# A graph layer on one Trainium2 core: window loads without a wait each, key/value stage without the bias product, first group prepared beside the key/value turns

## The chip, the cores and the metric

One core of one Trainium2 chip runs the whole program. The metric is the device time of one execution in microseconds, the median of three runs; lower is better.

## What is computed

The input is a matrix x of 3125 rows and 256 columns and a list of 53125 edges, sorted by their target. Cut to what matters:

```
h   = segment_sum((x @ W.T)[src] * norm, dst)        # GCN; norm from the degrees
l   = a*x + (1-a)*(h + b)
q,k,v = split(x @ w_qkv + b_qkv)                     # linear attention over 8 heads of 32
k,v = ln(k), ln(v)                                   # per head
mix = q @ (k.T @ v / N)  -> + x -> @ w1, gelu, @ w2  # small mlp
x1  = x + l + mix ;  x2 = ln(x1)                     # (in the kernel's arrangement)
w   = softmax(x2 @ Wr)                               # router over 8 experts, all computed
y   = sum_e w_e * (relu(bn(relu(bn(x2 @ W1_e)) @ W2_e)) @ Wo_e)
out = x2 + y
```

The layer norms run per row. Matrix products are done in a 32-bit format of TensorE that rounds its operands, so each operand is split into a rounded high part and a low part (the difference), and three products, high by high, high by low and low by high, make one.

## The kernel before

The rows are padded to 28 tiles of 112 rows. Four tiles make a group, and there are seven groups. Each engine has an instruction stream written by hand, and semaphores order the streams; nothing is scheduled by a planner.

**Start, 0 to 76 us.** VectorE builds one-hot rows of the targets chunk by chunk (`one_hots`, L761), 18 chunks, and TensorE multiplies them into the degrees (L1247). From the degrees come the tile borders (`starts`) and a 16-bit table of scaled rows, high and low (`table_high` L534 on ScalarE, L857 on VectorE), which SP writes to memory. GpSimd gathers rows of that table for the edges (L442), eight gathers to a unit, two units to a tile, into the two halves of a buffer `G`; a half is free again when TensorE has used it.

**Key/value turns, 76 to 180 us.** One turn for each tile t: TensorE transposes the normalized rows (L1300), ScalarE copies the transposed tile's high part, VectorE subtracts the low part (`kv_low`, L918), SP writes both to memory for later use (L316). One turn later TensorE projects to keys and values (`kv_project`: a product of a row of ones with the bias `bkvs`, L1309, and six products L1311 to L1313), ScalarE and VectorE normalize, and two turns after that TensorE adds keys by values (L1320). SP loads one window of the edge list in each turn (`load_window`, L297), and waits for that window to have landed before it goes on:

```
for t in range(NT):
    if t + 1 < NT: load_window(t + 1)
    sp.wait_ge(S["xT_lo"], t + 1)
    ... write xT (L316)
    if t + 1 < NT: sp.wait_ge(S["win_in"], (t + 2) * 16)
    ... one expert's weights (L328), turns 1 to 8
```

At six turns, `UNIT_AT`, TensorE also sums one gathered unit by one-hot matrices (`agg`, L1341, eight matmuls).

**First group alone, 181 to 245 us.** After the key/value sums come small products that fold them into the mlp's weight (L1357, L1366), then tile by tile for group 0: own rows added (`agg_own`, L1071), transposed (L1448), `mlp(0)`, `project` (L1483 to L1485), `residual` (L1093), layer norm, `x2_cut` (L1087), then `layer1` of expert 0 (L1392 to L1394), the router and its softmax. In between, ScalarE and VectorE split the expert weights into high and low parts (`weights_high`, L588, and `weights_low`, L1028), all eight before group 0 starts.

**Groups, 245 us to the end.** `group(g, prepare, ahead)` runs the eight experts of group g on TensorE (layer1, layer2 at L1406 to L1412, layer3 at L1424 to L1426), and prepares group g+1 between them; ScalarE evicts (L616, L626), VectorE cuts low parts (`cut_low`, L1055) and adds the experts' outputs (`add_expert`, L1147). Groups 0 to 4 are one hardware loop, the last two are written out.

Of the kernel before, what the change touches and what calls it, by code (L numbers as in the profile page):

```python
# [21 lines left out]
P = 112  # L22
NT = 28
# [14 lines left out]
UNIT_AT = {6: 0, 10: 1, 14: 2, 18: 3, 22: 4, 26: 5}  # L38
KV_TURNS = NT + 3
# [17 lines left out]
def build(nc, x_d, edges_d, wffn_d, bn_d, wsm_d, col_d, row_d, bo_d, out_d):  # L57
# [12 lines left out]
    with ctx:  # L70
# [57 lines left out]
        for k, s in dict(kvn=[P, 2, 514], sq=[P, 512]).items():  # L128
# [3 lines left out]
        bkvs = sb("bkvs", [33, 512], f32r, pro)  # L132
        onesr = sb("onesr", [33, P], f32r, pro)
# [8 lines left out]
            gm=[128, 2, NH2], gb=[33, NH2], bkv=[33, 512], one33=[33, P],  # L142
# [8 lines left out]
        with ExitStack() as raw:  # L151
# [50 lines left out]
            "xs_hi tb_ready tb_out0 tb_out1 tb_out2 tb_out3 tb_out4 tb_out5 tb_out6 own_out win_in idx_ready "  # L202

            "wkv_ready wkv_hi wkv_lo wg_ps wg_ready wrest_hi wrest_lo w_hi w_lo bn_v bn_sd bn_ready rT_ps rT_sb wm_ps wm_hi wm_lo pro_over "

            "tr_ps xT_hi xT_lo xT_out0 xT_out1 xT_out2 xT_out3 kv_ps sq_ready s2_ready sd_ready kn_ready v_added kv_sum kvs_sb "

            "fb_zero fb_link fb_wt fb_idx fb_gath fb_oh fb_mm fb_sum fb_res fb_scaled fb_add fb_over "

            "gath0 gath1 dl_ready unit_done oh_ready agg_evac alo_ready ag_ready "  # L210
# [44 lines left out]

        def mt_of(q, t):
            return B[t % 2][:, 0:2 * P] if alone(q) else MT

        def mp_of(q, t):
            return B[5][:P, 0:D] if alone(q) and t % 2 else MP  # L260
# [11 lines left out]
        def _(sp):  # L272
# [21 lines left out]
            def load_window(t):  # L294

                v = sp.value_load(starts[0:1, ds(t, 1)], min_val=0, max_val=E - WIN)
                sp.dma_start(win[:, ds(t, 1), :, :].rearrange("p o s two -> p o (s two)"),  # L297
                             ef[ds(v * 2, 2 * WIN)].rearrange("(p o k) -> p o k", p=128, o=1))\
                    .then_inc(S["win_in"], 16)
# [11 lines left out]
            sp.wait_ge(S["win_in"], 16)  # L311
            for t in range(NT):
                if t + 1 < NT:
                    load_window(t + 1)
# [3 lines left out]
                if t + 1 < NT:  # L318
                    sp.wait_ge(S["win_in"], (t + 2) * 16)
                if t == 1:  # L320
# [27 lines left out]
            for t in range(2):  # L348
                load_base(t, t % 2)
# [9 lines left out]
            group_loads(0, TG)  # L359
# [21 lines left out]
        def _(pool):  # L381
# [36 lines left out]
            link(pool.memset(T["one33"][:, :], 0.0))  # L418
            for row in (0, 32):
                link(pool.memset(T["one33"][row:row + 1, :], 1.0))  # L420
# [26 lines left out]
            def tile_index(t, k):  # L447
                pool.wait_ge(S["win_in"], (t + 1) * 16)
                pool.tensor_copy(idx[:, k:k + 1, :], win[:, ds(t, 1), :, 0]).then_inc(S["idx_ready"], 1)
# [19 lines left out]
            with pool.If(needed > 0):  # L469
# [15 lines left out]
                pool.wait_ge(S["fb_add"], 16)  # L485
            pool.sem_inc(S["fb_over"], 1)
# [11 lines left out]
        def _(act):  # L498
# [19 lines left out]
            act.wait_ge(S["wkv_ready"], 2)  # L518
            act.activation(wkv[:, 0, :, :], wsm[:, :, O_KV:O_KV + 512], ACT.Copy).then_inc(S["wkv_hi"], 1)
            act.activation(T["sq"][0:33, :].bitcast(f32r), T["bkv"][:, :], ACT.Copy).then_inc(S["wkv_hi"], 1)  # L520
            act.activation(bkvs[0:32, :], T["bkv"][0:32, :], ACT.Copy).then_inc(S["wkv_hi"], 1)
            act.activation(onesr[:, :], T["one33"][:, :], ACT.Copy).then_inc(S["wkv_hi"], 1)
# [19 lines left out]
            def kv_high(t, k, i):  # L542
# [4 lines left out]
                act.activation(xT[:, k, 0, :, :], TRP[k % 2][:, 0:2 * P].rearrange("p (c n) -> p c n", c=2), ACT.Copy)\  # L547
                    .then_inc(S["xT_hi"], 1)
# [12 lines left out]
            def kv_turn(t):  # L561
                if 2 <= t < NT + 2:
                    kv_deviation(t - 2)
                if t < NT:
                    kv_high(t, t % XT, t // XT)
                if 1 <= t < NT + 1:
                    kv_square(t - 1, (t - 1) % XT)
# [8 lines left out]
            for t in range(NT + 2):  # L576
                kv_turn(t)
                if UNIT_AT.get(t, 0) % 2:
                    agg_low(UNIT_AT[t] // 2)

            act.wait_ge(S["wg_ready"], 2)
            for w, o, m in ((wgT, O_WT, D), (w2s, O_W2, D), (wrs, O_WR, EXP)):
                act.activation(w[:, 0, :, :], wsm[:, :, o:o + m], ACT.Copy).then_inc(S["wrest_hi"], 1)
# [11 lines left out]
            for e in range(4):  # L595
                weights_high(e)

            act.wait_ge(S["wm_ps"], 1)
            for c in range(2):
                act.activation(wms[:, 0, c, :], KVP[c][:, 0:D], ACT.Copy).then_inc(S["wm_hi"], 1)  # L600
            act.sem_inc(S["pro_over"], 1)
# [63 lines left out]
            agg_high(0, 0)  # L665
            mlp(0)
            agg_low(TG - 1)
# [14 lines left out]
            def group(g, prepare, ahead):  # L682
# [8 lines left out]
                for e in range(1, EXP - 1):  # L691
# [33 lines left out]
            with act.Fori(0, NG - 2) as g:  # L725
# [6 lines left out]
        def _(dve):  # L732
# [81 lines left out]
            for c in range(2):  # L814
# [6 lines left out]
                else:  # L821
                    ins.then_inc(S["wkv_ready"], 1)
                one_hots(9 + c)
            brow_v = T["rowv"][0:33, R_BKV:R_BKV + 512].rearrange("p (h d) -> p h d", d=HC)
            link(dve.reduce_sum(T["gb"][:, :], brow_v, axis=AX))
            link(dve.tensor_scalar(T["gb"][:, :], T["gb"][:, :], -1.0 / HC, None, ALU.mult))
            dve.tensor_tensor(T["bkv"][:, :].rearrange("p (h d) -> p h d", d=HC), brow_v, bc_in(T["gb"][:, :], HC),
                              ALU.add).then_inc(S["wkv_ready"], 1)
            for c in range(11, NCH):
# [32 lines left out]
            for n_pair in range(NT // 2):  # L862
# [7 lines left out]
            dve.wait_ge(S["wkv_hi"], 4)  # L870
            dve.tensor_tensor(wkv[:, 1, :, :], wsm[:, :, O_KV:O_KV + 512], wkv[:, 0, :, :].bitcast(f32), ALU.subtract)\
                .then_inc(S["wkv_lo"], 1)
            dve.tensor_tensor(bkvs[32:33, :], T["bkv"][32:33, :], T["sq"][32:33, :], ALU.subtract)\
# [41 lines left out]

            def kv_low(t, k):
                dve.wait_ge(S["xT_hi"], t + 1)
                dve.tensor_tensor(xT[:, k, 1, :, :], TRP[k % 2][:, 0:2 * P].rearrange("p (c n) -> p c n", c=2),  # L918
                                  xT[:, k, 0, :, :].bitcast(f32), ALU.subtract).then_inc(S["xT_lo"], 1)
# [26 lines left out]
            def kv_turn(t):  # L946
                if 2 <= t < NT + 2:
                    kv_norm(t - 2, t % XT)
                if t < NT:
                    kv_low(t, t % XT)  # L950
                if 1 <= t < NT + 1:
                    kv_squares(t - 1)
                if 2 <= t < NT + 2:
                    v_add(t - 2, t % XT, LAST if t - 2 == NT - 1 else P)

            def one_hot(t, half):

                if half == 0:
                    dve.wait_ge(S["win_in"], t * 16 + 16)
# [17 lines left out]
            for t in range(NT + 2):  # L977
                kv_turn(t)
                if t == 8:
# [5 lines left out]
                    dve.tensor_tensor(bnbi[:, :, :, :], T["bntmp"][:, :, :, :], bnv[:, :, 2, :, :], ALU.add)                        .then_inc(S["bn_ready"], 1)  # L985
                if t in UNIT_AT:
                    u = UNIT_AT[t]
                    one_hot(u // 2 + 1, u % 2)
                    if u % 2:
                        agg_sum(u // 2, ags[:, u // 2, :])  # L990

            dve.wait_ge(S["wg_ps"], 1)
# [615 lines left out]
```

## Time and profile before

| | |
|---|---|
| median of 3 runs (range) | 879.43 us (879.31 to 881.04) |
| the profiled execution | 882.8 us |
| its span in the trace | 881.0 us |
| mean granted TensorE clock over the span | 0.958 |
| TensorE busy | 788.3 us, 89% |
| VectorE, ScalarE, GpSimd busy | 503.3, 441.7, 498.3 us |

TensorE is busy all the time from about 282 us to the end. Before that its busy share in the page's slices of 22 us goes from 1 to 9 tenths, and the granted clock stands at 7 or 8 tenths in seven of the first 13. The profiled execution is 3.4 us above the median.

### The profile page before, as it was taken

To read this page: it belongs to the slowest core of one execution; us is meant where nothing else is said; L and a number is where in the kernel's file an instruction comes from. 1 tells how busy PE (TensorE), PEld (TensorE's weight loads), DVE (VectorE), ACT (ScalarE), POOL (GpSimd) and SP (SyncE) were. 2 spreads that over 40 slices of the span, in tenths; PEclk is the share of its full clock that TensorE was granted. 3 is DMA by queue.
4 is the path that set the end of the run, shared out by engine and by line. 5 is a ranking of instruction groups with operands and counts; after the bars stand their busy time and mean duration, and the time that the engine had idled before them with its cause. 6 is when DMAs were issued, how large, how long until landed. Compare 5 with 4: busy or idle time off the path is not lost.

```text
span 881.0 us, 13970 instructions
## 1 busy us (share of the span) xinstructions
PE 788.3 (89%) x4528; PEld 703.4 (80%) x4528; DVE 503.3 (57%) x1081; ACT 441.7 (50%) x718; POOL 498.3 (57%) x514
## 2 busy tenths in 40 slices
PE   1475969956879999999999999999999999999996
PEld 1363747745658999899989998999899999988895
DVE  6987746875453556555645564556545544554444
ACT  2864323344534555554656455555555545463652
POOL 4213734656577777777767777677767766400000
PEclk9999978977788999999999999999999999999999
DMA  9647864643333343433343334333433333200000
GB/s 245 191 146 232 272 220 141 180 138 113 100 111 101 112 117 112 141 105 105 102 145 115 106 106 149 107 106 102 153 113 100 111 104 97 82 1 22 1 1 22
DMA packets 56421, 104.06 MB, mean 118 GB/s; under 512 B 13669, under 2 KB 39877, under 8 KB 56258
## 3 DMA queue, kind: packets, MB, share of 16 engines
q0 software_dynamic: 22400, 61.96, 24.4%
q1 hardware_dynamic: 33986, 41.66, 15.0%
q8 instruction: 19, 0.31, 0.1%
q14 instruction: 16, 0.13, 0.0%
HBM read 84.31 MB, written 19.27 MB: 118 GB/s over the span
## 4 chain that ended last, share of the span: by engine, by line
PE 78%; DVE 9%; DMA 7%; issue 2%; ACT 1%; SPq 1%; POOL 1%; DVEq 0%; ACTq 0%; POOLq 0%
PE bank L1341 12%; PE bank L1424 6%; PE bank L1426 6%; PE bank L1425 6%; PE bank L1392 5%; PE bank L1406 5%; PE bank L1394 5%; PE bank L1393 5%; PE bank L1407 5%; PE bank L1412 5%; DMA win<-edges_in 4%; DVE one L761 3%; PE bank L1507 2%; PE bank L1483 1%; PE bank L1485 1%
## 5 line engine op out<-in xcount | busy, mean ns | idle before, releaser
L442 POOL DMA_INDIRECT G<-table_d,idx x448 | 472.4, 1055 | 199.6 <-issue 173.9
L616 ACT ACTIVATE t<-bank,bnbi,bnsc 128x448 f32<-128x448 f32 x224 | 156.2, 723 | 164.1 <-PE bank L1412 82.1
L1055 DVE TENSOR_TENSOR h<-t,h 128x896 fp32r<-128x896 f32 x112 | 121.7, 1092 | 192.7 <-ACT h L626 192.7
L626 ACT ACTIVATE h<-t 128x896 fp32r<-128x896 f32 x112 | 105.6, 949 | 67.5 <-PE bank L1426 67.3
L1424 PE MATMUL bank<-whi,h 128*112 128x256 f32 x448 | 128.7, 287 | 3.7 <-DVE acc L1147 3.7
L1425 PE MATMUL bank<-wlo,h 128*112 128x256 f32 x448 | 127.1, 284 | 0.0
L1426 PE MATMUL bank<-whi,h 128*112 128x256 f32 x448 | 126.8, 283 | 0.0
L1341 PE MATMUL bank<-G,oh 128*112 128x512 f16 x448 | 118.9, 411 | 3.0 <-DMA G<-table_d,idx 3.0
L1341 PEld LDWEIGHTS bank<-G,oh 128*112 128x112 f16 x448 | 101.9, 284 | 8.4 <-issue 5.1
L1392 PE MATMUL bank<-x2T,whi 128*128 128x448 f32 x224 | 90.6, 404 | 0.9 <-DVE x2T L1087 0.9
L1147 DVE SCALAR_TENSOR_TENSOR acc<-bank,wn,acc 112x256 f32<-112x256 f32 x196 | 81.7, 476 | 6.2 <-PE bank L1426 6.2
L1406 PE MATMUL bank<-h,whi 128*128 128x448 f32 x224 | 84.3, 377 | 0.0
L1394 PE MATMUL bank<-x2T,wlo 128*128 128x448 f32 x224 | 83.3, 372 | 0.0
L1424 PEld LDWEIGHTS bank<-whi,h 128*112 128x112 f32 x448 | 79.4, 177 | 4.6 <-issue 4.3
L1393 PE MATMUL bank<-x2T,whi 128*128 128x448 f32 x224 | 83.1, 371 | 0.0
L1407 PE MATMUL bank<-h,wlo 128*128 128x448 f32 x224 | 82.3, 368 | 0.0
L1425 PEld LDWEIGHTS bank<-wlo,h 128*112 128x112 f32 x448 | 79.7, 178 | 0.5
L1426 PEld LDWEIGHTS bank<-whi,h 128*112 128x112 f32 x448 | 79.8, 178 | 0.0
L1412 PE MATMUL bank<-h,whi 128*128 128x448 f32 x224 | 55.0, 367 | 0.0
L1247 PE MATMUL bank<-one 125*112 125x112 f16 x216 | 24.6, 304 | 33.7 <-DVE one L761 33.3
L1247 PEld LDWEIGHTS bank<-one 125*112 125x112 f16 x216 | 21.5, 209 | 36.7 <-DVE one L761 36.7
L1392 PEld LDWEIGHTS bank<-x2T,whi 128*128 128x128 f32 x224 | 43.1, 193 | 7.0 <-issue 2.7
(229 smaller groups left out, 1319.0 us busy)
## 6 DMA issues: line engine op xcount, KB each, us to landing
G<-table_d,idx POOLq DMA_INDIRECT x448
xnT_d<-xT SPq DMA_DIRECT2D x28, 224.0 KB, 2.8
xg<-xnT_d SPq DMA_DIRECT2D x7, 896.0 KB, 5.4
wraw<-wffn_in SPq DMA_DIRECT2D x8, 768.0 KB, 5.7
x_all<-x_in SPq DMA_DIRECT2D x4, 784.0 KB, 12.7
self_d<-xn SPq DMA_DIRECT2D x4, 784.0 KB, 4.6
base_d<-x_all POOLq DMA_DIRECT2D x4, 784.0 KB, 5.1
table_d<-tb SPq DMA_DIRECT2D x14, 224.0 KB, 3.0
```

The source lines that it names most:

```text
L442: pool.indirect_dma_start(G[:, u, s, :], None, table_d, bass.IndirectOffsetOnAxis(ap=idx[:, k, u * US + s:u * US + s + 1], axis=0),).then_ ...
L616: act.activation(buf[:, c, :], banks[c][:, 0:GN], ACT.Relu, bias=bnbi[:, l, e, c:c + 1], scale=bnsc[:, l, e, c:c + 1]).then_inc(S[name + " ...
L1055: dve.tensor_tensor(hi[:, 1, :, :], buf[:, :, :], hi[:, 0, :, :].bitcast(f32), ALU.subtract)\
L1341: ins = pe.matmul(AGG[:P, :], oh[:, half, :, s], G[:, half, s, :], start=half == 0 and s == 0, stop=half == 1 and s == US - 1)
L1392: pe.matmul(H1P[c][:, 0:GN], whi[:, e, 0, k, w], x2T[:, 0, k, :], start=k == 0, stop=False)
L1393: pe.matmul(H1P[c][:, 0:GN], whi[:, e, 0, k, w], x2T[:, 1, k, :], start=False, stop=False)
L1394: ins = pe.matmul(H1P[c][:, 0:GN], wlo[:, e, 0, k, w], x2T[:, 0, k, :], start=False, stop=k == 1)
L1406: pe.matmul(H2P[c][:, 0:GN], whi[:, e, 1, k, w], h1[:, 0, k, :], start=k == 0, stop=False)
L1407: pe.matmul(H2P[c][:, 0:GN], wlo[:, e, 1, k, w], h1[:, 0, k, :], start=False, stop=False)
L1424: pe.matmul(YP[t], h2[:, 0, k, w], whi[:, e, 2, k, :], start=k == 0, stop=False)
L1425: pe.matmul(YP[t], h2[:, 0, k, w], wlo[:, e, 2, k, :], start=False, stop=False)
L1426: ins = pe.matmul(YP[t], h2[:, 1, k, w], whi[:, e, 2, k, :], start=False, stop=k == 1)
```

## The change

- SP loads two windows in a turn, and waits for none of them; the first four have a semaphore each, the others one in common. Expert weights are loaded in every second turn from turn 2, and the base rows of the first four tiles at turn 7.
- The bias product of the projection goes. The bias, centred and less the weights' column sums, is added to the weights before they are split (column sums on TensorE after one-hot chunk 11, three operations on VectorE), and 1 is added to each transposed row.
- The low part of the transposed tile is made in PSUM: TensorE subtracts the high part with a negative identity (`kv_rest`), and ScalarE copies what is left. The projection runs two turns behind the transpose, the sum four.
- A seventh unit is summed at turn 30. Small preparations of weights move from the end of the stage into turns 4, 9, 13, 15 and 17. Own rows are scaled by ScalarE in the first two turns.
- Transposes and projections of the first group's aggregated rows run beside the small products after the sums, in the buffers of `h2` and of the output banks.
- The weights of experts 3 to 7 are split in group 0, which is written out for that: `weights_high(e+2)` on ScalarE and `weights_low(e+2)` on VectorE in iteration e.

```
@@ SP
-            sp.wait_ge(S["win_in"], 16)
             for t in range(NT):
-                if t + 1 < NT:
-                    load_window(t + 1)
+                for w in (2 * t + 1, 2 * t + 2):
+                    if w < NT:
+                        load_window(w)
...
-                if t + 1 < NT:
-                    sp.wait_ge(S["win_in"], (t + 2) * 16)
...
-                if 1 <= t < 1 + EXP:
-                    e = t - 1
+                if t >= 2 and t % 2 == 0 and t < 2 + 2 * EXP:
+                    e = t // 2 - 1
                     sp.dma_start(wraw[:, e, :, :, :], wffn_d[:, e, :, :, :]).then_inc(S[f"w_in{e}"], 16)
+                if t == 7:
+
+                    for i in range(TG):
+                        sp.dma_start(bs[:, i % 2, i // 2, :], base_d[i * P:i * P + P, :]).then_inc(S[f"bs_in{i % 2}"], 16)
@@ ACT
+            def kv_low(t, k):
+                act.wait_ge(S["lo_ps"], t + 1)
+                act.activation(xT[:, k, 1, :, :], TRP[k % 2][:, 0:2 * P].rearrange("p (c n) -> p c n", c=2), ACT.Identity,
+                               bias=onec[:, :]).then_inc(S["xT_lo"], 1)
...
             for t in range(TG):
-                if t < TG - 1:
-                    agg_high(0, t + 1)
                 deviation(0, t)
                 norm(0, t)
-                weights_high(t + 4)
+                if t == 0:
+                    weights_high(2)
...
+                    if first and e + 2 < EXP:
+                        weights_high(e + 2)
                     expert_relu(1, g, e)
@@ DVE
+            one_hots(11)
+            one_hots(12)
+            dve.wait_ge(S["wkv_cs"], 1)
+            link(dve.scalar_tensor_tensor(out=T["bkv"][:, :], in0=KVP[0][:, :], scalar=-1.0, in1=T["bkv"][:, :],
+                                          op0=ALU.mult, op1=ALU.add))
+            for c in range(2):
+                wv = wsm[:, c, O_KV:O_KV + 512]
+                dve.scalar_tensor_tensor(out=wv, in0=T["bkv"][:, :], scalar=1.0 / D, in1=wv, op0=ALU.mult, op1=ALU.add)\
+                    .then_inc(S["wkv_ready"], 1)
+            for c in range(13, NCH):
                 one_hots(c)
...
                     cut_low("l2", g, e)
+                    if first and e + 2 < EXP:
+                        weights_low(e + 2)
                     if prepare and e in (1, 3, 5):
                         agg_cut(q, e // 2 + 1)
                     add_expert(g, e - 1)
@@ PE
+                if c == 11:
+                    pe.wait_ge(S["consts"], CONSTS)
+                    pe.wait_ge(S["wkv_ready"], 1)
+                    for k in range(2):
+                        ins = pe.matmul(KVP[0][:, :], T["ones"][:, :], wsm[:, k, O_KV:O_KV + 512], start=k == 0, stop=k == 1)
+                    ins.then_inc(S["wkv_cs"], 1)
...
+            def kv_rest(t, k):
+                pe.wait_ge(S["xT_hi"], t + 1)
...
+                for c in range(2):
+                    ins = pe.matmul(TRP[k % 2][:, c * P:c * P + P], negI[:, :], xT[:, k, 0, c, :], start=False, stop=c == 1,
+                                    skip_group_check=True)
+                ins.then_inc(S["lo_ps"], 1)
...
-                pe.matmul(out, onesr[:, :], bkvs[:, :], start=True, stop=False)
...
+            transpose_first(0)
+            transpose_first(1)
             pe.wait_ge(S["kvs_sb"], 1)
...
+            for t in range(TG - 1):
+                pe.wait_ge(S["mt_lo"], t + 1)
+                project_first(t, 0, h2, wgT)
+            transpose_first(TG - 1)
...
-            agg_transpose(0, 0)
             mlp(0)
-            agg(TG - 1, 1)
-            for t in range(TG):
-                project(0, t)
-                if t < TG - 1:
-                    agg_transpose(0, t + 1)
-            agg(TG, 0)
+            pe.wait_ge(S["mt_lo"], TG)
+            project_first(TG - 1, 0, h2, wgT)
+            agg(TG, 0)
+            pe.wait_ge(S["g_lo"], 1)
+            for t in range(TG):
+                project_first(t, 1, gT, w2s).then_inc(S["mp_ps"], 1)
+            agg(TG, 1)
             for t in range(TG):
                 x2_transpose(0, t)
             layer1(0, 0)
             route(0)
-            agg(TG, 1)
...
-            with pe.Fori(0, NG - 2) as g:
+            group(0, True, True)
+            with pe.Fori(1, NG - 2) as g:
```

VectorE's stream from the last one-hot chunks on (`one` is a chunk, `p_bkv` the bias row, `p_deg` the degrees), before:

```order
L825 TENSOR_REDUCE p_gb<-p_rowv 33x16
L826 TENSOR_SCALAR p_gb<-p_gb 33x16
L827 TENSOR_TENSOR p_bkv<-p_rowv,p_gb 33x512
L761 TENSOR_TENSOR one<-iotaC,ab_f 125x2688 x7
L834 TENSOR_SCALAR p_deg<-bank 112x28
```

and now:

```order
L853 TENSOR_REDUCE p_gb<-p_rowv 128x16
L854 TENSOR_SCALAR p_gb<-p_gb 128x16
L855 TENSOR_TENSOR p_bkv<-p_rowv,p_gb 128x512
L789 TENSOR_TENSOR one<-iotaC,ab_f 125x2688 x2
L860 SCALAR_TENSOR_TENSOR p_bkv<-bank,p_bkv 128x512
L864 SCALAR_TENSOR_TENSOR wsm<-p_bkv,wsm 128x512 x2
L789 TENSOR_TENSOR one<-iotaC,ab_f 125x2688 x5
L871 TENSOR_SCALAR p_deg<-bank 112x28
```

Three operations, the first of which reads a result of TensorE, now stand between chunks 12 and 13.

VectorE's stream in group 0, from the end of iteration 2 through iteration 3 (`h` is a cut low part, `wlo` an expert's low weights, `acc` the sum over experts, `aT` the next group's aggregated rows); before, this piece was a part of the loop and had no `wlo` row, and the last three stood ahead of the loop:

```order
L1028 TENSOR_TENSOR wlo<-wraw,whi 128x1536 x3
L1235 UNCONDITIONAL_BRANCH
L1235 ISA
L1081 TENSOR_TENSOR aT<-bank,aT 128x224
L1127 ISA
```

and now, in the group itself:

```order
L1118 TENSOR_TENSOR h<-t,h 128x896
L1078 TENSOR_TENSOR wlo<-wraw,whi 128x1536
L1215 SCALAR_TENSOR_TENSOR acc<-bank,wn,acc 112x256 x4
L995 TENSOR_SCALAR dl<-win,tbase 128x16
L999 TENSOR_TENSOR oh<-iota_rep,dl 128x896
L1170 RECIPROCAL rs<-sd 112x1
L1172 SCALAR_TENSOR_TENSOR nm<-mv,rs 112x1
L1005 SCALAR_TENSOR_TENSOR ag<-bank,rd,alo 112x256
L1134 SCALAR_TENSOR_TENSOR ag<-bs,ro,ag 112x256
L1118 TENSOR_TENSOR h<-t,h 128x896 x2
```

A low-weights row has moved into each of five iterations, directly behind the second cut.

TensorE's stream of one key/value turn (`xn` the normalized rows, `xT` their transpose, `p_kvn` normalized keys and values), before:

```order
L1300 MATMUL bank<-ident,xn 128x112 x2
L1309 MATMUL bank<-bkvs,onesr 112x512
L1311 MATMUL bank<-wkv,xT 112x512
L1312 MATMUL bank<-wkv,xT 112x512
L1313 MATMUL bank<-wkv,xT 112x512
L1311 MATMUL bank<-wkv,xT 112x512
L1312 MATMUL bank<-wkv,xT 112x512
L1313 MATMUL bank<-wkv,xT 112x512
L1320 MATMUL bank<-p_kvn 128x129 x2
```

and now:

```order
L1368 MATMUL bank<-ident,xn 128x112 x2
L1388 MATMUL bank<-wkv,xT 112x512
L1389 MATMUL bank<-wkv,xT 112x512
L1390 MATMUL bank<-wkv,xT 112x512
L1388 MATMUL bank<-wkv,xT 112x512
L1389 MATMUL bank<-wkv,xT 112x512
L1390 MATMUL bank<-wkv,xT 112x512
L1377 MATMUL bank<-xT,negI 128x112 x2
L1397 MATMUL bank<-p_kvn 128x129 x2
```

The bias product has left the turn, and two products of 112 columns have come in behind the projection.

## Rows read from the trace of the kernel before

**Rows 1.** Windows of the kv stage, all engines (us, busy, clock, DMA share, GB/s):
```profile
79.00:101.00 22.00, 22.00 (x81) 15.55 (x80) 13.10 (x30) 7.01 (x18) 16.47 (x18) 1.00 0.82 258
120.00:138.00 18.00, 14.12 (x42) 10.17 (x41) 7.38 (x17) 3.76 (x10) 2.83 (x3) 0.53 0.51 176
```

**Rows 2.** Waits of the SP queue (us, times, mean us):
```profile
SPq L328 <- DMA win<-edges_in: 26.6, 8, 5.1
```

**Rows 3.** TensorE by line, kv stage (busy, mean ns, idle before):
```profile
L1309 PE MATMUL bank<-bkvs,onesr 33*112 33x512 f32 x28 | 14.9, 533 | 18.2 <-DVE xT L918 18.1
```

**Rows 4.** Timeline of TensorE, kv stage (start, us, line, idle before):
```profile
77.78 0.77 PE L1309 MATMUL bank<-bkvs,onesr 33*112 33x512 f32 x1 [10.28 <-DVE xT L918]
92.55 0.35 PE L1300 MATMUL bank<-ident,xn 112*128 112x112 f32 x2
95.18 0.35 PE L1300 MATMUL bank<-ident,xn 112*128 112x112 f32 x2
180.08 1.29 PE L1320 MATMUL bank<-p_kvn 112*128 112x129 f32 x8
```

**Rows 5.** Timeline of VectorE at the start:
```profile
46.33 10.60 DVE L761 TENSOR_TENSOR one<-iotaC,ab_f 125x2688 f16<-125x2688 f16 x7
75.28 0.68 DVE L873 TENSOR_TENSOR bkvs<-p_bkv,p_sq 1x512 fp32r<-1x512 f32 x1
```

**Rows 6.** Timeline of TensorE at the start:
```profile
56.99 1.37 PE L1247 MATMUL bank<-one 125*112 125x112 f16 x12 [0.18 <-DVE one L761]
64.67 2.08 PE L1281 MATMUL bank<-wsm,p_ones 128*128 128x256 f32 x4 [0.62 <-DVE flag L867]
```

**Rows 7.** Timeline of GpSimd, first gathers:
```profile
79.56 1.07 POOL L442 DMA_INDIRECT G<-table_d,idx  x1 [13.69 <-issue]
89.78 0.97 POOL L442 DMA_INDIRECT G<-table_d,idx  x1 [0.16 <-POOL idx L449]
```

**Rows 8.** Timeline of TensorE from the kv sums into the first group:
```profile
188.40 1.22 PE L1357 MATMUL bank<-wsm,p_kvs 128*128 128x256 f32 x2 [4.14 <-DVE p_kvs L1016]
197.48 2.08 PE L1366 MATMUL bank<-wsm,p_rT 128*128 128x256 f32 x4 [3.84 <-DVE p_rb L1037]
206.49 0.64 PE L1448 MATMUL bank<-ident,ag 112*128 112x112 f32 x2 [3.73 <-DVE ag L1071]
233.41 0.74 PE L1392 MATMUL bank<-x2T,whi 128*128 128x448 f32 x1 [0.87 <-DVE x2T L1087]
245.49 0.38 PE L1448 MATMUL bank<-ident,ag 112*128 112x112 f32 x2 [2.17 <-DVE ag L1071]
261.36 3.77 PE L1341 MATMUL bank<-G,oh 128*112 128x512 f16 x8 [3.01 <-DMA G<-table_d,idx]
311.85 0.55 PE L1392 MATMUL bank<-x2T,whi 128*128 128x448 f32 x1
```

**Rows 9.** Timeline of VectorE from the first residual on:
```profile
215.26 0.42 DVE L1093 TENSOR_TENSOR x<-bank,bs 112x256 f32<-112x256 f32 x1 [0.45 <-PE bank L1485]
245.06 5.09 DVE L1028 TENSOR_TENSOR wlo<-wraw,whi 128x1536 fp32r<-128x1536 f32 x3
311.41 1.09 DVE L1055 TENSOR_TENSOR h<-t,h 128x896 fp32r<-128x896 f32 x1 [1.16 <-ACT h L626]
```

**Rows 10.** ScalarE by line, 215.2 to 233.5:
```profile
L588 ACT ACTIVATE whi<-wraw 128x1536 fp32r<-128x1536 f32 x4 | 5.9, 1467 | 0.0
L658 ACT ACTIVATE xn<-x,nm,rs 112x256 f32<-112x256 f32 x4 | 2.4, 601 | 1.7 <-DVE nm L1104 1.7
```

**Rows 11.** Windows around the idle stretches of the first group (columns as rows 1):
```profile
215.26:233.41 18.15, 11.57 (x58) 9.19 (x56) 10.88 (x33) 12.58 (x20) 9.86 (x10) 0.81 0.38 116
246.00:250.00 4.00, 4.00 (x13) 3.50 (x14) 4.00 (x3) 1.55 (x2) 4.00 (x1) 0.63 0.12 37
262.00:270.00 8.00, 8.00 (x20) 5.64 (x19) 2.13 (x5) 1.29 (x2) 6.17 (x7) 0.50 0.37 107
```

More of the change, by code:

```diff
@@ L254, in alone, with window_in @@
             return isinstance(q, int) and q == 0
+        def window_in(eng, t):
+            if isinstance(t, int) and t < WIN_FIRST:
+                eng.wait_ge(S[f"win_in{t}"], 16)
+            else:
+                eng.wait_ge(S["win_rest"], 16 * (NT - WIN_FIRST))
         def mt_of(q, t):
@@ L259, in mp_of @@
         def mp_of(q, t):
-            return B[5][:P, 0:D] if alone(q) and t % 2 else MP
+            return YP[t] if alone(q) else MP
         def mt_count(q, at):
@@ L358, in _ @@
             load_xg(1)
-            group_loads(0, TG)
+            for t in range(2):
+                sp.wait_ge(S["mp_free"], 3 + t)
+                load_base(TG + t, t)
             ov = out_d.rearrange("(g t p) d -> g p t d", t=TG, p=P)
@@ L594, in _, with agg_high_first @@
             act.wait_ge(S["own_out"], 64)
-            for e in range(4):
-                weights_high(e)
+            def agg_high_first(t):
+                act.wait_ge(S["mt_ps"], t + 1)
+                act.activation(h2[:, 0, :, t * P:t * P + P], mt_of(0, t).rearrange("p (c n) -> p c n", c=2), ACT.Copy)\
+                    .then_inc(S["mt_hi"], 1)
+            weights_high(0)
+            for t in range(TG - 1):
+                agg_high_first(t)
+            weights_high(1)
+            agg_low(TG - 1)
             act.wait_ge(S["wm_ps"], 1)
@@ L680, in _, with group @@
             agg_low(TG)
-            def group(g, prepare, ahead):
+            def group(g, prepare, ahead, first=False):
                 q = g + 1
@@ L723, in group @@
                     softmax(q)
-            with act.Fori(0, NG - 2) as g:
+            group(0, True, True, True)
+            with act.Fori(1, NG - 2) as g:
                 group(g, True, True)
@@ L1090, in residual @@
             def residual(q, t):
-                dve.wait_ge(S["mp_ps"], q * 8 + (t + 1))
-                dve.tensor_tensor(x1[:, t, :], mp_of(q, t), bs[:, t % 2, 0, :], ALU.add).then_inc(S["mp_free"], 1)
+                if alone(q):
+                    dve.wait_ge(S[f"bs_in{t % 2}"], 32)
+                    dve.wait_ge(S["mp_ps"], t // 2 * 2 + 2)
+                else:
+                    dve.wait_ge(S["mp_ps"], q * 8 + (t + 1))
+                dve.tensor_tensor(x1[:, t, :], mp_of(q, t), bs[:, t % 2, t // 2 if alone(q) else 0, :], ALU.add)\
+                    .then_inc(S["mp_free"], 1)
                 dve.wait_ge(S["mp_free"], q * 8 + (t + 1))
@@ L1174, in _, with group @@
             agg_add(1, 0)
-            for e in range(5, EXP):
-                weights_low(e)
-            def group(g, prepare, ahead):
+            def group(g, prepare, ahead, first=False):
                 q = g + 1
@@ L1233, in group @@
                     router_weights(q)
-            with dve.Fori(0, NG - 2) as g:
+            group(0, True, True, True)
+            with dve.Fori(1, NG - 2) as g:
                 group(g, True, True)
@@ L1444, in small_bank @@
                 after(pe, "mp_free", mp)
-            def transposes(src, dst):
-                for c in range(2):
-                    ins = pe.transpose(dst[:, c * P:c * P + P], src[:, 128 * c:128 * c + 128], ident[:P, :P])
-                ins.then_inc(S["mt_ps"], 1)
             def agg_transpose(q, t):
```

249 lines of the change are left out of this document (143 added, 106 removed).

## The prediction, made before the changed kernel ran

> **What bounds the kernel now.** The page's slices come first: TensorE is full from 282 us to the end, so time can only be won or lost there by a new wait, and the stages before it hold the idle time. I then read those stages in order: waits, timelines of each engine, windows.
>
> At the start VectorE sets the pace: TensorE's twelve matmuls on a chunk (1.37) wait for VectorE's chunk, 1.51 each [rows 5, 6]. The kv stage is TensorE's, from its first projection at 77.78 to the end of the last sum at 181.4 [rows 4], but with holes: SP waited 26.6 us for windows before weight loads [rows 2], so the transposed tile's copy out, and with it the buffer, came late; TensorE's projection stood idle 18.2 us in all, put down to VectorE's low part, which was itself held up by SP [rows 3]. Of that 10.28 are the first projection's wait for the table [rows 4]; 7.9 remain. In 120 to 138 the granted clock is .53, that is for most of it the lower of the two levels, after such idle stretches [rows 1]. From 181 to 266 small chains alternate between engines, with idle stretches of 4.14, 3.84, 3.73, 2.17 and 3.01 on TensorE [rows 8].
>
> **The change, term by term** (us, against the profiled execution's 882.8, which is 3.4 over the median of 879.4).
>
> *Start, +5.9.* Every float32 product of the program leaves two records; the two of L1281, 256 columns each, took 1.87 from 64.67 to the next work at 66.54, 2.08 by the record with its overlap [rows 6]. The new column sums are two of 512, so 3.7. They start when chunk 11's matmuls end, 1.37 behind chunk 11, while VectorE needs 1.51 for chunk 12 and then idles: 1.37 + 3.7 - 1.5 = 3.6. Then three operations on 128x512, .7 each by the nearest row, the bias's low part of 512 elements, .68 [rows 5]: 2.2 with gaps. Sum 5.8 to 5.9; were a sum of 512 columns only as dear as one of 256, 3.9, and 6.5 with an exchange of semaphores at each step. Behind it stand the degrees, the table and the first gather (79.56 becomes 85.4 [rows 7]).
>
> *Before the first projection, -1.7.* L873's .68 [rows 5] and two low parts (128x224 each, by estimate .5 with its gap beside that .68) leave VectorE. The first projection comes at 82.
>
> *kv stage, -14.6.* Without the waits for windows: -7.9 [rows 2, 3]. The clock: 14.12 busy at .53 would be 7.5 at full, -6.6 [rows 1]. A turn loses the bias product (.53 on average, less at full clock) [rows 3] and gains two products of 112 columns (.35 for a pair like them, in a turn of 2.63 from 92.55 to 95.18 [rows 4]): between 0 and -.2, I take -.08 in some 20 warm turns, -1.6. Against it stand the weight preparations that VectorE now does between turns: a few passes over 128x256 to 128x512 at .5 to .7 [rows 5]; TensorE is the pace of a turn, so I take 1.5 of them, between 0 and 3. ScalarE's extra copy of a low part is covered by its idle time (busy 7.01 of 22 [rows 1]); without that cover it would show as TensorE waiting at the projection. Bounds of the stage: -9 (the clock stays low) to -16.
>
> *After the sums, -5.8.* From the last sum to `mlp(0)` the waits of 3.84 and 3.73 [rows 8] go, because transposes and half of the projections of the first group fill them; the projections and transposes (by estimate 2.5: a pair of transposes at .35, and three tiles of six products of 256 columns, each tile some quarter of the 2.63 of a turn with six of 512 [rows 4]) come in their place: 7.6 less 2.5 is -5.1, and -.7 because the preparations are no longer ahead of the folding. Nothing to -7.
>
> *First residual to layer1(0, 0), -8.0.* It took 18.15, in which ScalarE was busy 12.58 [rows 9, 11]: three of four high parts (1.47 each, 4.4) and three copies of transposed rows (128x224, by estimate 1.1 beside .6 for 112x256 [rows 10]) leave it. What stays is 7.1. In front of it come residual and statistics (.42 [rows 9] and as much again, with gaps 1.15), within it four handoffs to VectorE and back (1.7 [rows 10]), and the last cut's end lies beside them: 10. Bounds: -6.5 (handoffs doubled) to -11 (7.1 alone).
>
> *layer1(0, 0) to the next group's units, -8.9.* Eight matmuls of a unit (3.77 at a clock of .50, so 1.9 [rows 8, 11]) move from behind the router into the wait before layer1. The wait for a gather, 3.01 [rows 8], goes: the unit that waits uses the half of the buffer that the moved unit frees, which is now free a whole layer1 and router earlier, and the three low parts (5.09, [rows 9]) at the head of group 0 go too. With it go four of the eight microseconds at .50 behind it [rows 11]. The clock lost after 245.49's wait stays.
>
> *Group 0, +10.1.* This is the term against the change. `weights_low(e+2)` stands right behind the second cut of iteration e, and layer1(e+2) opens the next iteration's products after one unit. In an iteration of group 0 before, without it, the cut ran 311.41 to 312.5 and layer1 started at 311.85 [rows 8, 9]. A low part takes 1.70 (a third of 5.09 [rows 9]), so it ends at 314.1: 2.25 late. Next to a transpose or a slower unit it is 1.75 late. Five iterations, 2.0 each. `weights_high` (1.47 [rows 10]) stands between two evictions on ScalarE and just fits. In the add of experts that follows on VectorE nothing else waits.
>
> *The clock after these waits, +7.5.* After TensorE's wait of 2.17 at 245.49 the granted clock was .63 for four busy microseconds [rows 8, 11], 1.5 lost; after 3.01 it was .50 for eight, 4.0 lost. The new waits are like the first: 5 x 1.5. Between 0 and 20.
>
> Sum: 5.9 - 1.7 - 14.6 - 5.8 - 8.0 - 8.9 + 10.1 + 7.5 = -15.5. The profile would be 867.3, the median **864**. The likeliest case by itself has a range of 856 to 870.
>
> **Rivals.**
>
> *No waits in group 0 (846).* If the low part lands before layer1 wants it, both last terms go: 864 - 17.6. For it: the rows are of one iteration of five, and in others a bias, a projection or a transpose stands between. Against it: such work is small beside 2.25, and the chain cut, low part, layer1 has no slack in [rows 8, 9]. .14.
>
> *The kv stage becomes the DMA engines' (872).* In 79 to 101 they were busy at .82 and moved 258 GB/s [rows 1]. By the shapes a turn will move .39 MB of weights (128x1536 floats every second turn), .23 of transposed rows, .26 of gathers (eight of 128 rows of 1 KB a unit, a unit in four turns) and a window: .90 MB, at 258 GB/s 3.5 a turn, where TensorE needs 3.0 with its share of a unit (2.55 by the terms above, and a quarter of 1.9). Over 16 turns +8. Against it: the weights may land late without harm, only the store of transposed rows holds a buffer. .18. The Trainium skill's page "DMA: Bandwidth & Descriptors", section "Issuing engines are not separate DMA queues", says that transfers started by different engines run on the same 16 engines and interleave, which speaks for this rival; no row here shows a store delayed by a weight load alone. By that rule the time is the 872 above, by the row of waits alone 864.
>
> *The gather stays late (871).* Gathers of a unit take 10.2 (79.56 to 89.78 [rows 7]), the first starts 5.9 later, and the stage is shorter: the wait of 3.01 and its 4.0 of clock stay. Against it: two units are held in advance, and a unit is needed in every 11 us. .09.
>
> *Slower (over 881).* Only group 0 can do it: without its waits the sum is -33, so from 6.6 lost in each of five iterations on the change is a loss. If one wait keeps the clock low until the next, an iteration of some 11 us takes 22: 5 x 13 = 65, less 33, 911. A cost of 4.0 as after the gather's wait instead of 1.5 gives 877, still under. .07.
>
> *The change does nothing (about 879)*: if the waits for windows were only the name of a wait for transfers that the DMA engines can't speed up, and all else cancels with group 0. .04.
>
> **Numbers.** My forecast has .48. Below 845 I see .06 at most, of the first rival; above 874 the slower one, no change, and the tail of the DMA rival: .13. So the range is 845 to 874. A measurement of this kernel can't tell less than .2% from no change, about 1.8 us. Faster: .48 + .14 + .18 + .09 and a little of the rest, .90; within: .03; slower: .07.
>
> **What the changed profile would show.** First gather at 85.4 and a VectorE wait of 3.6 for the column sums; no wait of SP for windows ahead of the weights; last projection near 168, the clock in the kv stage at 1.0 for most of it; `mlp(0)` near 189, the first residual near 197, layer1(0, 0) near 207; five waits of layer1 for VectorE's low part, 1.75 to 2.25 each, in the first 80 us after it, with the granted clock below 1 behind them; groups 1 to 6 as long as now. I am wrong if layer1 in group 0 never waits, if the kv stage's projections wait for low parts, or if the clock stays at the lower level through group 0.

## The result, and the profile after

The changed kernel takes 865.44 us (median of four runs, 864.29 to 866.4) against 880.23 (879.31 to 881.49) beside it: a ratio of .983, with an interval of .9808 to .9853. The forecast was 864. The profiled execution took 866.4, with a span of 864.6, 16.4 less than the profiled execution before.

The timeline of TensorE gives the landmarks (start, duration, engine, line, operation, tiles, and in brackets the idle time before it and what ended it). Five of the kernel before that [rows 4] and [rows 8] do not have:

```profile
183.10 0.71 PE L1320 MATMUL bank<-p_kvn 101*128 101x129 f32 x4 [1.73 <-DVE p_kvn L933]
...
206.81 0.72 PE L1435 MATMUL bank<-xg,wms 128*128 128x448 f32 x1
...
251.79 0.45 PE L1392 MATMUL bank<-x2T,whi 128*128 128x448 f32 x1
...
266.17 0.74 PE L1392 MATMUL bank<-x2T,whi 128*128 128x448 f32 x1
...
338.91 0.36 PE L1392 MATMUL bank<-x2T,whi 128*128 128x448 f32 x1
```

and of the changed kernel:

```profile
83.31 0.75 PE L1388 MATMUL bank<-wkv,xT 128*112 128x512 f32 x1
...
173.94 0.71 PE L1397 MATMUL bank<-p_kvn 101*128 101x129 f32 x4
...
190.89 0.44 PE L1543 MATMUL bank<-xg,wms 128*128 128x448 f32 x1 [0.94 <-DVE cm L1105]
...
209.25 0.74 PE L1500 MATMUL bank<-x2T,whi 128*128 128x448 f32 x1 [0.87 <-DVE x2T L1150]
...
221.07 0.63 PE L1435 MATMUL bank<-ident,ag 112*128 112x112 f32 x2 [2.67 <-DVE ag L1134]
...
227.70 0.45 PE L1500 MATMUL bank<-x2T,whi 128*128 128x448 f32 x1
...
236.80 0.47 PE L1500 MATMUL bank<-x2T,whi 128*128 128x448 f32 x1
...
250.90 0.47 PE L1500 MATMUL bank<-x2T,whi 128*128 128x448 f32 x1 [1.87 <-DVE wlo L1078]
...
264.23 0.47 PE L1500 MATMUL bank<-x2T,whi 128*128 128x448 f32 x1 [2.09 <-DVE wlo L1078]
...
276.14 0.47 PE L1500 MATMUL bank<-x2T,whi 128*128 128x448 f32 x1 [1.87 <-DVE wlo L1078]
...
291.02 0.47 PE L1500 MATMUL bank<-x2T,whi 128*128 128x448 f32 x1 [2.08 <-DVE wlo L1078]
...
302.94 0.47 PE L1500 MATMUL bank<-x2T,whi 128*128 128x448 f32 x1 [1.87 <-DVE wlo L1078]
...
321.68 0.37 PE L1500 MATMUL bank<-x2T,whi 128*128 128x448 f32 x1
```

The five waits of `layer1` for low parts are there, as forecast, 9.8 us together. The row 180.08 of [rows 4], which the prediction took for the last sum, is followed by one more at 183.10, so the stage before was 106.0 long. Layer1(g, e) is the first layer of expert e for group g; the rows of L1392 and L1500 are its first products for (0, 1), (0, 2) and (1, 0) before, and from 209.25 on for (0, 0) to (1, 0) after. With the rows shown ahead of the prediction the stages are:

| stage | before | after | difference | forecast |
|---|---|---|---|---|
| to the first projection | 77.8 | 83.3 | +5.5 | +4.2 |
| first projection to the end of the last sum | 106.0 | 91.3 | -14.7 | -14.6 |
| to `mlp(0)` | 23.0 | 16.2 | -6.8 | -5.8 |
| `mlp(0)` to first residual (after: 198.18) | 8.5 | 7.3 | -1.2 | 0 |
| first residual to layer1(0, 0) | 18.2 | 11.1 | -7.1 | -8.0 |
| layer1(0, 0) to layer1(1, 0) | 105.5 | 112.4 | +6.9 | +8.7 |
| to the end of the span | 542.1 | 542.9 | +0.8 | 0 |

VectorE's timeline at the start, and GpSimd's first gather:

```profile
47.71 3.02 DVE L789 TENSOR_TENSOR one<-iotaC,ab_f 125x2688 f16<-125x2688 f16 x2
54.26 0.69 DVE L860 SCALAR_TENSOR_TENSOR p_bkv<-bank,p_bkv 128x512 f32<-128x512 f32 x1 [3.53 <-PE bank L1320]
54.99 1.29 DVE L864 SCALAR_TENSOR_TENSOR wsm<-p_bkv,wsm 128x512 f32<-128x512 f32 x2
56.20 7.51 DVE L789 TENSOR_TENSOR one<-iotaC,ab_f 125x2688 f16<-125x2688 f16 x5
```

```profile
86.37 1.08 POOL L448 DMA_INDIRECT G<-table_d,idx  x1 [13.72 <-issue]
```

Between chunks 12 and 13, 5.47 us go by: 3.53 of wait and 1.94 of work (forecast 5.8 to 5.9). The rest of the gather's +6.8 against [rows 7] arose ahead of the new operations: the chunks answering to [rows 5] start 1.4 later.

Windows of all engines (busy and count of TensorE, its weight loads, VectorE, ScalarE, GpSimd; granted clock; DMA share; GB/s), the kv stage of the kernel before first:

```profile
77.78:183.81 106.03, 96.40 (x409) 71.01 (x410) 69.65 (x157) 33.66 (x85) 61.12 (x66) 0.92 0.65 203
```

and of the changed kernel:

```profile
83.31:174.65 91.34, 81.65 (x441) 66.19 (x440) 64.14 (x142) 47.16 (x117) 64.47 (x68) 0.97 0.76 251
209.00:221.00 12.00, 9.15 (x36) 8.51 (x36) 5.71 (x13) 4.37 (x6) 8.98 (x9) 0.50 0.31 90
236.80:321.68 84.88, 75.11 (x437) 69.52 (x437) 47.82 (x90) 43.41 (x63) 56.26 (x57) 0.96 0.32 92
250.00:260.00 10.00, 9.10 (x59) 8.69 (x60) 4.97 (x12) 5.50 (x7) 7.14 (x7) 1.00 0.26 72
260.00:270.00 10.00, 7.91 (x42) 7.17 (x41) 6.77 (x14) 5.42 (x8) 7.31 (x8) 1.00 0.38 108
270.00:280.00 10.00, 8.13 (x42) 7.42 (x41) 6.25 (x9) 3.70 (x6) 6.90 (x8) 0.84 0.28 80
290.00:300.00 10.00, 8.98 (x54) 8.55 (x55) 5.51 (x12) 6.35 (x8) 7.87 (x8) 1.00 0.28 80
300.00:310.00 10.00, 8.13 (x37) 7.33 (x37) 6.19 (x11) 1.90 (x5) 7.14 (x7) 0.83 0.31 91
```

The kv stage ran nearly all the time at the upper level of the clock (.97; before .92, with the .53 of [rows 1] in 120 to 138). Of the five waits of group 0, two have a lower clock behind them (.84 and .83 in a window of ten), three have not (1.00), which is far less than the forecast took. From layer1(0, 0) to the softmax it stood at .50.

Groups of TensorE's instructions by line in the kv stage (busy, mean ns, idle time before them and what ended it):

```profile
L1388 PE MATMUL bank<-wkv,xT 128*112 128x512 f32 x56 | 24.5, 438 | 5.4 <-DVE p_kvn L969 5.3
...
L1420 PE MATMUL bank<-G,oh 128*112 128x512 f16 x56 | 15.6, 427 | 2.4 <-DMA G<-table_d,idx 2.4
L1377 PE MATMUL bank<-xT,negI 128*128 128x112 f32 x52 | 9.6, 266 | 1.8 <-ACT xT L553 1.8
```

The projection no longer waits for low parts as in [rows 3]. It waits 5.4 us for VectorE's normalized tiles, mostly in the turns behind a unit, where VectorE has one-hot matrices and own rows to make, 1.8 for ScalarE's high parts, and 2.4 for the gathers of the first unit, which start later than before.

### The profile page after: what moved, and what is told of

It is laid out like the page before. It is cut to its first block, busy times and chain, and to the rows that moved or that the text cites. A ratio compares the mean times of both kernels' runs of the same rounds, so it can differ in the third digit from the quotient of the medians.

```text
span 864.6 us, 13857 instructions
## 1 busy us (share of the span) xinstructions
PE 772.2 (89%) x4560; PEld 697.1 (81%) x4560; DVE 495.2 (57%) x1057; ACT 453.8 (52%) x748; POOL 493.2 (57%) x511
## 3 DMA queue, kind: packets, MB, share of 16 engines
q1 hardware_dynamic: 33474, 41.20, 14.9%
## 4 chain that ended last, share of the span: by engine, by line
PE 78%; DVE 10%; ACT 4%; SPq 3%; issue 3%; DMA 2%; DVEq 0%; ACTq 0%
PE bank L1420 10%; PE bank L1532 6%; PE bank L1534 6%; PE bank L1533 6%; PE bank L1500 6%; PE bank L1514 6%; PE bank L1502 5%; PE bank L1501 5%; PE bank L1515 5%; PE bank L1520 5%; DVE one L789 3%; PE bank L1610 2%; PE bank L1586 1%; PE bank L1587 1%; PE bank L1588 1%
## 5 line engine op out<-in xcount | busy, mean ns | idle before, releaser
L1420 PE MATMUL bank<-G,oh 128*112 128x512 f16 x448 | 117.1, 406 | 3.6 <-DMA G<-table_d,idx 3.6
L1500 PE MATMUL bank<-x2T,whi 128*128 128x448 f32 x224 | 90.5, 404 | 10.6 <-DVE wlo L1078 9.8
L1500 PEld LDWEIGHTS bank<-x2T,whi 128*128 128x128 f32 x224 | 43.2, 193 | 18.2 <-DVE wlo L1078 11.3
```

Of the source, the lines that this page charges most:

```text
L1420: ins = pe.matmul(AGG[:P, :], oh[:, half, :, s], G[:, half, s, :], start=half == 0 and s == 0, stop=half == 1 and s == US - 1)
L1500: pe.matmul(H1P[c][:, 0:GN], whi[:, e, 0, k, w], x2T[:, 0, k, :], start=k == 0, stop=False)
```

## The experiments

Each is one edit of the changed kernel, where nothing else is said. Medians are of four runs, ten for the third.

**The low part ahead of the second cut.**

```
-                    cut_low("l2", g, e)
                     if first and e + 2 < EXP:
                         weights_low(e + 2)
+                    cut_low("l2", g, e)
```

> The changed kernel with one line moved: weights_low(e+2) of group 0 stands ahead of the second cut instead of behind it. Theory: the five waits of layer1 for a low part (1.87, 2.09, 1.87, 2.08, 1.87, together 9.8 us) and the clock lost behind them (about 4 us, from the times between the layer1 of group 0 with and without the waits) go: 865.4 - 13.8 = 851.6, between 849 and 856. Rival: the low part now delays the second cut, and layer3 or the add of experts waits instead: 860 or more.

853.5 us (852.97 to 854.69); ratio to before .9721 (.9701 to .9742). VectorE and TensorE in one iteration of group 0, TensorE's waits for low parts (us, times, longest), and the window that answers to 236.80 to 321.68:

```profile
246.32 1.73 DVE L1078 TENSOR_TENSOR wlo<-wraw,whi 128x1536 fp32r<-128x1536 f32 x1
247.96 1.09 DVE L1118 TENSOR_TENSOR h<-t,h 128x896 fp32r<-128x896 f32 x1
```

```profile
248.21 0.55 PE L1500 MATMUL bank<-x2T,whi 128*128 128x448 f32 x1
```

```profile
PE bank L1500 <- DVE wlo L1078: 1.0, 3, 0.4
```

```profile
236.33:308.80 72.47, 71.52 (x438) 66.85 (x438) 47.42 (x90) 43.43 (x63) 56.16 (x53) 1.00 0.35 101
```

The low part now runs while VectorE would wait for ScalarE, the cut ends .8 behind layer1's start, which doesn't need it. Three of the five layer1 still wait, .4 at most and 1.0 together. From layer1(0, 2) to layer1(1, 0) the trace has 72.5 instead of 84.9: 8.8 of waits, and 3.6 of clock (TensorE is busy 71.5 instead of 75.1 with the same products). The theory held. This one line is worth some 10 to 12 us (.9721 against .983 and, in a later run, .9854 of the changed kernel), where the whole change won 13 to 15.

**The column sums early, their use late.**

```
-                if c == 11:
+                if c == 9:
                     ... column sums on TensorE
...
-            dve.wait_ge(S["wkv_cs"], 1)
-            ... three operations
-            for c in range(13, NCH):
-                one_hots(c)
+            for c in range(13, NCH):
+                one_hots(c)
+            dve.wait_ge(S["wkv_cs"], 1)
+            ... three operations, and ScalarE's high part of the weights behind its copy of the counts
```

> The changed kernel with the column sums on TensorE after chunk 9 instead of 11, and the three operations that use them, with ScalarE's high part of the weights, behind the last chunk, where VectorE waits 3.57 us for the degrees anyway. Theory: of the 5.5 us that the fold costs at the start (3.53 of wait and 2.0 of work) some .6 stay; the degrees, the first gather and the first projection come 4.9 earlier (gather at 81.5), and all of it reaches the end: 860.5. Rival: the time is lost again in the kv stage, where transfers or VectorE set the pace: 865, with a longer kv stage.

861.51 us (861.16 to 861.93); .9809 (.9789 to .9828). VectorE, and GpSimd's first gather:

```profile
47.43 10.45 DVE L789 TENSOR_TENSOR one<-iotaC,ab_f 125x2688 f16<-125x2688 f16 x7
57.80 0.68 DVE L862 SCALAR_TENSOR_TENSOR p_bkv<-bank,p_bkv 128x512 f32<-128x512 f32 x1
58.51 1.29 DVE L866 SCALAR_TENSOR_TENSOR wsm<-p_bkv,wsm 128x512 f32<-128x512 f32 x2
61.45 0.19 DVE L871 TENSOR_SCALAR p_deg<-bank 112x28 f32<-112x28 f32 x1 [1.65 <-PE bank L1329]
```

```profile
80.83 1.07 POOL L448 DMA_INDIRECT G<-table_d,idx  x1 [14.01 <-issue]
```

The three operations lie in the wait for the degrees, and the gather comes 5.5 earlier. 5.1 of it is left in the span of the trace, 3.9 in the medians, 2 in the ratios (.983 and .9809), whose intervals overlap. By the trace the start is worth nearly what it costs, and the kv stage gives none of it back (90.9 instead of 91.3); the times alone say only 2 to 5.

**Windows with a wait again.**

```
-                for w in (2 * t + 1, 2 * t + 2):
-                    if w < NT:
-                        load_window(w)
+                if t + 1 < NT:
+                    load_window(t + 1)
                 ... store of transposed rows
+                if t + 1 < NT:
+                    window_in(sp, t + 1)
```

> The changed kernel with the window part undone alone: one window a turn, and SP waits for it to land before it goes on (weights still every second turn). Theory: the waits on transposed rows come back in the turns with weight loads, with the lower clock behind them, 8 to 14.5 us: 873 to 880. Rival: the windows were not the cause, the weights' spacing or the deeper pipeline was: 865 to 868.

879.77 us (875.92 to 884.87); 1.0016 (.9989 to 1.0043) of the kernel before: all that the change wins is gone, though everything else of it is there. SP's waits, and TensorE's in 110 to 165 (us, times, longest):

```profile
SPq L303 <- DMA win<-edges_in: 38.1, 17, 5.0
...
SPq L335 <- DMA win<-edges_in: 9.5, 8, 2.2
```

```profile
PE bank L1379 <- ACT xT L555: 13.6, 10, 3.0
```

SP waits 47.6 us for windows in these two rows. The store of transposed rows comes late, ScalarE can't write the next tile into the buffer, and TensorE waits for ScalarE. The kv stage has 106.2, as before.

**The kernel before with the windows alone.**

```
@@ SP, kernel before
-                if t + 1 < NT:
-                    load_window(t + 1)
+                for w in (2 * t + 1, 2 * t + 2):
+                    if w < NT:
+                        load_window(w)
...
-                if t + 1 < NT:
-                    sp.wait_ge(S["win_in"], (t + 2) * 16)
```

> The kernel before with the window part alone: two windows a turn without a wait, weight loads in turns 1 to 8 as they were. Theory: the 7.9 us of waits and the 6.6 us of clock go: 880.2 - 14.5 = 866, between 864 and 872. Rival: eight weight loads in eight turns fill the transfer engines, the transposed rows' stores wait behind them, and little is won: 877 to 880.

867.29 us (865.77 to 868.41); .9878 (.9856 to .99). The kv stage's last sum, and the window of the stage:

```profile
167.31 0.71 PE L1326 MATMUL bank<-p_kvn 101*128 101x129 f32 x4 [1.73 <-DVE p_kvn L939]
```

```profile
76.91:168.02 91.11, 88.45 (x409) 65.92 (x410) 69.32 (x157) 33.41 (x85) 61.15 (x66) 0.95 0.73 237
```

From the first projection (76.91) the stage takes 91.1, though eight weight loads still follow one another in eight turns. So the windows alone shorten it by 14.9, as much as the whole change does: TensorE is idle for 2.7 us of it instead of 9.6, and busy for 88.4 instead of 96.4. The rest of the change shortens it by next to nothing beyond one unit's 2.0 that it has moved in.

**The weights of experts 3 to 7 split ahead of group 0 again** (`weights_high(t + 4)` in the first group's tiles, low parts 4 to 7 behind `agg_add(1, 0)`).

> The changed kernel with the expert weights of 3 to 7 split ahead of group 0 again: high parts 2 and 3 behind the folding, 4 to 7 one in each tile's norm, low parts 3 to 7 ahead of group 0. Theory: the five waits and their clock go (-13.8), and the first group gets longer by three more high parts on ScalarE than now (+4.4) and by low parts on VectorE ahead of group 0's first cut (+2 to +6): 858, between 856 and 862, so that the deferral by itself won nothing. Rival: the splitting is hidden in the first group's waits: 852, as with the low part ahead of the cut. Second rival: it eats the whole: 866 or more.

856.26 us (855.18 to 857.94); .9721 (.9672 to .9769). layer1(0, 0) to layer1(1, 0) takes 97.0 instead of 112.4, and the first residual to layer1(0, 0) 15.0 instead of 11.1. Of TensorE's waits in that stage this one is the largest:

```profile
212.99 0.98 PE L1435 MATMUL bank<-ident,xn 112*128 112x112 f32 x4 [6.66 <-DVE x2T L1149]
```

So the deferral as it was written cost some 10 us (856.26 against 866.1 of the run below, beside it). With the low part ahead of the cut it costs nothing; that it then wins something is not shown, since both versions stand at .9721 of the kernel before.

**The unit (4, 1) behind the router again, alone and with the splitting ahead of group 0.** First the changed kernel once more beside them:

> The changed kernel once more, unchanged, so that the next three have it on their chip. Every theory: .983 of the kernel before, 863 to 866.

866.1 us (861.97 to 871.65), .9854 (.9794 to .9914). The unit alone:

```
-            agg(TG, 1)
             for t in range(TG):
                 x2_transpose(0, t)
             layer1(0, 0)
             route(0)
+            agg(TG, 1)
```

> The changed kernel with the unit (4,1) behind the router again instead of ahead of the transposes. Theory of the prediction: the wait for a gather in iteration 1 of group 0 (3.0 before) comes back with some 4 us of clock, and the unit's own 2 us: +7 to +9, 873. Rival: the wait went because gathers start earlier against group 0, not because the unit moved: +0 to +3, 865 to 868.

869.33 us (865.01 to 874.2), .9853 (.98 to .9907): no difference that these runs can tell. In the trace the wait for the gather in iteration 1 is .40, not 3. So the unit's place alone doesn't bring the wait back. What else had been there is in GpSimd's timeline of the kernel before (gathers of that unit):

```profile
244.31 0.97 POOL L442 DMA_INDIRECT G<-table_d,idx  x1 [0.55 <-issue]
245.59 5.38 POOL L442 DMA_INDIRECT G<-table_d,idx  x1 [0.30 <-issue]
251.28 0.95 POOL L442 DMA_INDIRECT G<-table_d,idx  x1 [0.31 <-issue]
```

One gather took 5.38 instead of .95, from 245.59 to 250.97. The three low parts of [rows 9] ran on VectorE from 245.06 to 250.15. So the last run has both edits, and with them four low parts in a row under that unit's gathers.

> The changed kernel with both the splitting of weights 3 to 7 ahead of group 0 and the unit (4,1) behind the router: each alone showed at most .5 us of wait for a gather in group 0. Theory: VectorE's low parts in a row (4 of 1.7, 6.8 us) stop a gather instruction of GpSimd that starts under them, as the one at 245.59 of the kernel before took 5.38 beside three of them; that gather takes some 4 to 7 us instead of .95, and TensorE's wait of 1 to 3 us for the gather in iteration 1 of group 0 comes back. Rival: the wait of before came of later gathers as a whole; all gathers take .95 to 2.3, and no wait over .5 comes back.

GpSimd, VectorE and TensorE of this kernel:

```profile
222.94 7.13 POOL L448 DMA_INDIRECT G<-table_d,idx  x1 [0.30 <-issue]
```

```profile
222.49 6.76 DVE L1077 TENSOR_TENSOR wlo<-wraw,whi 128x1536 fp32r<-128x1536 f32 x4
```

```profile
241.40 3.77 PE L1420 MATMUL bank<-G,oh 128*112 128x512 f16 x8 [5.09 <-DMA G<-table_d,idx]
```

The gather that started .45 behind the first low part ended .8 behind the last, and TensorE's wait came back, with the lower clock behind it (a unit in 3.77). One run, 860.37 us. The splitting ahead alone has no such wait, because GpSimd had then already fetched the unit when the low parts ran. So the wait needs both, the unit behind the router and low parts in a row over its gathers; the change took both away, and either would have been enough.

**Three edits together.** The first two edits, and ScalarE's high part of expert 2 behind its copies of x2.

> The changed kernel with three edits: the low part ahead of the second cut, the column sums after chunk 9 with their operations behind the last chunk, and the high part of expert 2 on ScalarE behind the copies of the first group's x2 instead of between the norms of tiles 0 and 1. Theory: the first edit's 12 us, the second's 4, and 1.4 of the third (ScalarE's 1.47 no longer ahead of three norms) add up: 848, between 846 and 850. Rival: the second edit's gain isn't additive, since its earlier start meets a transfer-bound kv stage: 852.

846.38 us (845.77 to 847.5); .9609 (.9562 to .9656). The first residual to layer1(0, 0) takes 9.9. The times of the edits add up, though the third was not run alone: this version beats both kernels. Then, on top of it, units 0 to 5 one turn later:

> The kernel with the three edits (846.4), and units 0 to 5 summed one turn later (turns 7, 11, ..., 27), unit 6 at turn 30 as it was. Theory: TensorE's wait of 5.78 for the first unit's gathers in the kv stage is a wait for the table and the gathers, which one turn of 2.55 shortens, with some clock behind it: 843, between 842 and 845. Rival: units 5 and 6 come closer together and unit 6 or 7 waits instead: 846 or more.

845.24 us (843.77 to 847.03); .9603 (.9545 to .9662). In the trace the wait for the first unit's gathers is gone, and others for ScalarE and for a gather before group 0 (2.52) have come. The two can't be told apart.

## Why the prediction was right

**Start.** Right, 5.5 of wait and work between two chunks for 5.9 forecast; the experiment took it away and won 2 to 5. About 1 us that came with it at the very first operations was not foreseen.

**kv stage.** Right in cause: the windows' waits held the stores, the stores the buffers, and the clock fell in the holes. The third and fourth runs show the cause from both sides, and in the fourth TensorE is idle 7.0 us less and busy 8.0 less, where the prediction had 7.9 and 6.6. The rest of its sum came out by luck. It had -1.6 for a turn without the bias product, +1.5 for waits, and nothing for the unit of 2.0 that moves into the stage. Against the fourth run TensorE is busy 6.8 less in the changed kernel, with that unit and at a clock of .97 instead of .95, and idle 7.0 more (5.4, 2.4 and 1.8 for VectorE, the first gathers and ScalarE, instead of 2.7 in all). Both terms were several times too small, and they cancel. The rival of the transfers' engines fell: 251 GB/s at a share of .76 over the stage, a clock of .97, and weight loads in eight turns in a row made no difference to the stage in the fourth run. The page of the Trainium skill that the prediction named is not contradicted, since transfers that SP and GpSimd issued ran together there; they had room.

**First group.** Each stage came within 1.3 us of its term. One more microsecond was won between `mlp(0)` and the first residual, where the projection of the aggregated rows now stands ahead. Apart from the splitting of weights no run took these terms one by one.

**layer1(0, 0) to the next units.** Here a step was wrong. The -8.9 had three parts. The unit moved out from behind the router won nothing: layer1(0, 0) to layer1(0, 1) took 18.4 and takes 18.5. In both kernels TensorE then waits for VectorE's rows of the next group, which stand behind the softmax (2.17 and 2.67), and after the change it runs at .50 until there. The wait for the gather went. The prediction gave two reasons, the half of the buffer that is free earlier and the low parts that go; the runs with one of the two undone (no wait, and .40) and with both undone (5.09) show that each was enough, and that the low parts act by stopping a gather, which it didn't say. The clock behind that wait came back as said: with the wait gone too, layer1(0, 1) to layer1(0, 2) takes 9.1 instead of 14.4, and by estimate another 2.0 were lost before at .50 from 266 to 270 [rows 11]. Together some -7.2 instead of -8.9.

**Group 0.** The term of the waits was right: 9.8 for 10.1, five of them, all by the same low part. The clock behind them was mis-sized: 3.6 by the first experiment, 7.5 in the sum. One wait of 2.17 with a loss of 1.5 was taken for the rule; here two of five such waits brought a lower clock. Some .7 of the stage is assigned to nothing.

That the median came within 2 us of 864 is in part luck. The start cost 1.3 us more, and 1.7 less was won behind the router and .9 less ahead of it; but the two stages after the sums gave 2.2 more, and the clock of group 0 took 3.9 less. The small terms of the kv stage cancel besides.

The net of 15 hides what it is made of: the windows alone win 11 (.9878 of the kernel before). All the other parts together win nothing where the windows wait (1.0016, the third run) and some 2 to 4 where they don't (.983 and .9854), hardly more than these runs can tell, since what they win in the first group is paid at the start and in group 0.

## What to carry to other kernels

A wait on a queue that only issues transfers holds everything queued behind it, here the stores that free a buffer; let the reader wait for the transfer's semaphore (here four windows had one each and the others one in common), and let the queue go on. Work that is put off into a busy stage belongs where its engine waits anyway: the place of one line decided whether some 10 us were lost. When a change wins less than its parts, undo the parts one by one; the dear ones were two that cost, not those that failed to win.

## What the runs showed of the hardware

VectorE's subtraction of two operands in SBUF stops a gather that GpSimd issues: 5.38 us beside three of 5.09, 7.13 beside four of 6.76, .95 alone. The Trainium skill's page "SBUF — State Buffer", section "Who interferes with whom", says that a VectorE instruction with two SBUF inputs contends with a GpSimd instruction that reads SBUF; its section "Summary: rules for kernel authors" says that the second one to issue is blocked until the first finishes. The two traces agree, and show more than one instruction: with three or four subtractions in a row the gather got through only behind the last. With two in a row it did not have to wait for the last. This is from the run with the splitting ahead of group 0 alone, VectorE and GpSimd:

```profile
215.51 3.42 DVE L1077 TENSOR_TENSOR wlo<-wraw,whi 128x1536 fp32r<-128x1536 f32 x2
```

```profile
215.88 2.20 POOL L448 DMA_INDIRECT G<-table_d,idx  x1 [0.30 <-issue]
```

The gather ended at 218.08, the second subtraction at 218.93. What decides whether a gather gets in between is open.

What stays open besides: in every trace of the changed kernel and its variants VectorE's first operation ended at 9.73 to 9.75, though it began anywhere from 8.07 to 8.65, and the chunks began about 1 us later than before. GpSimd's constants, of which the change removes some, end at 9.5 there and at 10.5 before. No run took that apart.
